# Second feature half in float32 with its low part by GpSimd, token weights by GpSimd, in the linear-attention stage of a two-layer decoder

## The chip, the cores and the metric

The kernel runs on one core of a Trainium2 chip. The metric is device microseconds of one execution. Three runs of the kernel before gave a median of 2445.98 us (2445.26 to 2450.11).

## The reference

Two decoder layers are computed on `x` (16 batch elements, 56 tokens, 256 features) with a context of 1500 tokens per batch element. Each layer is mixing, cross attention and an expert network, each followed by an addition and a layer norm. The change lies in the first cross attention, which is linear: there is no softmax over the 1500 context tokens. Per batch element and per head pair

```
k   = ctx @ Wk + bk                     # 1500 x 256
v   = ctx @ Wv                          # 1500 x 256
f   = relu(k_head @ Wkf)                # features, 64 per head, 16 heads: 1500 x 1024
kv  = sum over tokens of  f * mask * [v, 1]
out = relu(q_head @ Wqf) @ kv[v] / (relu(q_head @ Wqf) @ kv[1] + eps)
```

The mask is one weight per token. Matmuls in bfloat16 on split numbers carry the float32 precision: a float32 number is kept as a high bfloat16 part and a low part, the number minus the high part.

## The kernel before

One program goes through six stages; the first, `linear_layers`, does the first layer's convolution mixing, the cross attention above and their norms. It takes about the first 649 us of the span. It is the only stage that the change touches.

**The loop.** The stage runs `SLOTS` = 192 slots. Slot `s` is tile `t` of batch element `i` (`i, t = divmod(s, 12)`), a tile being 125 context tokens; four tiles make a group `g` of 500 tokens. Each engine runs the same loop over the slots in its own queue, in an order written out by hand, and the engines meet only in semaphores. In a slot the following is done for its tile:

- *values*: TensorE 6 matmuls (L483), ScalarE the high part times the token's mask into `vb[..., 0:32]` (L668), VectorE the low part into `vb[..., 33:65]` (L773). Columns 32 and 65 of `vb` hold the token weights themselves, high and low.
- *features*, in two halves `c` = 0 and 1 of 512 columns, each in a bank of PSUM of its own (3 and 4): TensorE 4 matmuls (L493), ScalarE the relu into `fh` (L664), VectorE relu minus `fh` into `fl` (L780). TensorE may write a bank again when VectorE's low part of it is done (`f_ready`).
- *keys*, in odd slots only, for the group two ahead: TensorE 6 matmuls of 500 columns (L470), ScalarE the high part with the bias (L652), VectorE the low part (L768).
- *token weights*, in slot 1 of each batch element: ScalarE two operations of 125x96 (L676) for all its 12 tiles, once the batch element before has been summed up.
- *context*, in slots 3, 7 and 11, for a group of the next batch element: ScalarE the high part `ch` of 128x1000 (L660), GpSimd the low part `cl` (L408, `split`).
- *low keys*, in the same slots: GpSimd a tiny operation on itself (L415, the tick) and four DMA issues (L419) that bring the low keys into place. The high keys go over the DMA queue of SyncE.
- *state*: TensorE 16 matmuls (L506) that sum features times `vb` over the tokens, for the tile of the slot **before**, at the end of the slot. It needs that tile's feature and value parts, and in tile 0 also the token weights and that the sum before has been taken out (VectorE `state`, in slot 1).

Between keys and state, each slot has a piece of the rest of the stage, dealt out one per slot: the convolution (float32 matmuls in slots 17 to 34, one VectorE operation in slots 19 to 100, its output in 101 to 108, norms and turns up to 119) and then the queries (a period of nine slots each from 120 on).

The orders per slot that the prediction uses are: TensorE `values`, `features(0)`, `features(1)`, `keys`, `conv`, `query`, `state` of the slot before; ScalarE `values`, `features(0)`, `features(1)`, `keys`, token weights, `context`, `conv`, `query`; VectorE `state` of the batch element before (slot 1), `values`, `features(0)`, `features(1)`, `keys`, `conv`, `query`; GpSimd only norm powers, `split` and `low_keys`.

A later stage already reads high parts as the upper half of a float32 number (`upper`, the odd bfloat16 words of the buffer) and has GpSimd subtract it from the number (L1804); its matmuls load weights through such a view (L1889).

Of the kernel before, what the change touches and what calls it, by code (L numbers as in the profile page):

```python
# [13 lines left out]
F32 = mybir.dt.float32  # L14
BF16 = mybir.dt.bfloat16
ALU = mybir.AluOpType
# [44 lines left out]
class Env:  # L61
# [19 lines left out]
    def sb(self, ctx, name, shape, dt):  # L81
        return ctx.enter_context(self.nc.sbuf_tensor(name, shape, dt))
# [114 lines left out]
HPF = P  # L197
# [5 lines left out]
def linear_layers(env):  # L203
# [21 lines left out]
    with ExitStack() as ctx:  # L225
# [15 lines left out]
        vb = sb("vb", [TT, NTT, NPAIR, 66], BF16)  # L241
        fh = sb("fh", [TT, 2, 2, 512], BF16)
        fl = sb("fl", [TT, 2, 2, 512], BF16)
# [35 lines left out]
        wf_hi, wf_ready = sem("wf_hi"), sem("wf_ready")  # L279
        f_ps, f_hi, f_ready = sem("f_ps"), sem("f_hi"), sem("f_ready")  # L280
        m_ready = sem("m_ready")
        kv_ps, kv_own, kv_ready, bd_zero = sem("kv_ps"), sem("kv_own"), sem("kv_ready"), sem("bd_zero")

# [115 lines left out]
        def _(pool):  # L399
# [11 lines left out]
            def low_keys(i, g):  # L411
# [5 lines left out]
                for pair in range(4):  # L417
                    rows = slice(pair * PC, (pair + 1) * PC)
                    pool.dma_start(kk[2 * PC:3 * PC, g, pair, :, :], kl[rows, g, :, :]).then_inc(kl_ready[g], 16)  # L419

            def power(n, lo, hi, count):
                pool.wait_ge(n.var_ready, count)
                pool.tensor_tensor(env.rstd[:, lo:hi], env.var[:, lo:hi], env.minus_half[:, lo:hi],
                                   ALU.pow).then_inc(n.rstd_ready, 1)
# [13 lines left out]
            for s in range(SLOTS):  # L438
                i, t = divmod(s, NTT)
                if s == 4:  # L440
                    power(pre, 0, NT, 1)
# [21 lines left out]
        def _(pe):  # L463
# [22 lines left out]
            def features(i, t, c):  # L486
                g, j = t // GT, t % GT
                if j == 0 and c == 0:
                    pe.wait_ge(kk_ready[g], 16 * 8 * (i + 1))
                    pe.wait_ge(kl_ready[g], 16 * 4 * (i + 1))  # L490
                pe.wait_ge(f_ready, (i * NTT + t) * 2 + c + 1)
                for pair in range(4):
                    m = pe.matmul(ps[0:TT, F_BANK + c, pair * HPF:(pair + 1) * HPF],  # L493
                                  kk[:, g, pair, c, j * TT:(j + 1) * TT], wf[:, :], start=True, stop=True)
                m.then_inc(f_ps, 1)

            def state(i, t):
                pe.wait_ge(v_ready, i * NTT + t + 3)
                pe.wait_ge(f_ready, (i * NTT + t) * 2 + 2 + 2)
                if t == 0:  # L500
                    pe.wait_ge(m_ready, i + 1)
                    pe.wait_ge(kv_ready, i + 1)
                for p in range(NPAIR):
                    c, o, a = p // 4, (p % 4) * 66, (p % 4) * HPF
                    for f, w in ((fh, 66), (fl, 33)):
                        m = pe.matmul(ps[:, KV_BANK + c, o:o + w], f[:, t % 2, c, a:a + HPF], vb[:, t, p, 0:w],  # L506
                                      start=(t == 0 and p % 4 == 0 and w == 66), stop=(t == NTT - 1),
                                      skip_group_check=True)
                if t == NTT - 1:
                    m.then_inc(kv_ps, 1)  # L510

# [137 lines left out]
        def _(act):  # L649
# [12 lines left out]
            def features(i, t, c):  # L662
                act.wait_ge(f_ps, (i * NTT + t) * 2 + c + 1)
                act.activation(fh[:, t % 2, c, :], ps[0:TT, F_BANK + c, :], ACT.Relu).then_inc(f_hi, 1)  # L664

            def values(i, t):
                act.wait_ge(v_ps, i * NTT + t + 1 + NTT)
                act.activation(vb[:, t, :, 0:32], ps[0:TT, bank(t), 0:D].rearrange("p (a e) -> p a e", a=NPAIR),  # L668
                               ACT.Copy, scale=mask[:, i, t:t + 1]).then_inc(v_hi, 1)

            def weights_of_tokens(i):

                if i:
                    act.wait_ge(kv_ps, i)
                for lo, m in ((32, mh), (65, ml)):
                    n = act.activation(vb[:, :, :, lo], bcast(m[:, i, :], 2, NPAIR), ACT.Copy)  # L676
                n.then_inc(m_ready, 1)

# [42 lines left out]
            def query(s):  # L721
# [8 lines left out]
                if FIN + 4 <= s < FIN + 8:  # L730
                    for t in range(2 * (s - FIN - 4), min(2 * (s - FIN - 4) + 2, NT - 1)):
                        turned(t, fin)

            act.wait_ge(w_loaded, 96)
            act.activation(wh[:, :], w32[:, :], ACT.Copy).then_inc(w_own, 1)
# [10 lines left out]
            for s in range(SLOTS):  # L746
# [4 lines left out]
                if made(i, t):  # L751
                    keys(*made(i, t))
                if t == 1:
                    weights_of_tokens(i)
                if t % GT == GT - 1 and i + 1 < B:
# [7 lines left out]
        def _(v):  # L763
# [13 lines left out]

            def features(i, t, c):
                v.wait_ge(f_hi, (i * NTT + t) * 2 + c + 1)
                v.scalar_tensor_tensor(fl[:, t % 2, c, :], ps[0:TT, F_BANK + c, :], 0.0, fh[:, t % 2, c, :],  # L780
                                       ALU.max, ALU.subtract).then_inc(f_ready, 1)

            def state(i):

                v.wait_ge(kv_ps, i + 1)
                acc = ps[:, KV_BANK:KV_BANK + 2, 0:4 * 66].rearrange("p c (a w) -> p c a w", w=66)
# [119 lines left out]
            v.sem_inc(v_ready, 2)  # L906
            v.sem_inc(f_ready, 2)
            v.sem_inc(kv_ready, 1)
# [8 lines left out]
            for s in range(SLOTS):  # L917
# [3 lines left out]
                values(i, t)  # L921
                features(i, t, 0)
                features(i, t, 1)
                if made(i, t):
# [1362 lines left out]
```

## Time and profile before

| | |
|---|---|
| median of three runs | 2445.98 us |
| profiled execution, its time | 2453.75 us |
| its span, first to last instruction | 2451.8 us |
| TensorE busy (mean granted clock 0.948) | 2213.0 us, 90% |
| VectorE busy | 1572.3 us, 64% |
| GpSimd busy | 1513.4 us, 62% |
| ScalarE busy | 1185.8 us, 48% |

The shares are averages over six stages with different limits, so for a change in one stage the table only says where not to stop reading. In the profile's slices the first stage is the one in which VectorE is fuller and GpSimd emptier than later. TensorE's matmuls are pipelined and their ends modelled: a busy TensorE there is not TensorE at its peak.

### The profile page before, as it was taken

To read this page: it belongs to the slowest core of one execution; us is meant where nothing else is said; L and a number is where in the kernel's file an instruction comes from. 1 tells how busy PE (TensorE), PEld (TensorE's weight loads), DVE (VectorE), ACT (ScalarE), POOL (GpSimd) and SP (SyncE) were. 2 spreads that over 40 slices of the span, in tenths; PEclk is the share of its full clock that TensorE was granted. 3 is DMA by queue.
4 is the path that set the end of the run, shared out by engine and by line. 5 is a ranking of instruction groups with operands and counts; after the bars stand their busy time and mean duration, and the time that the engine had idled before them with its cause. 6 is when DMAs were issued, how large, how long until landed. Compare 5 with 4: busy or idle time off the path is not lost. (4 is left out here: it accounts for less than half of the span.)

```text
span 2451.8 us, 58475 instructions
## 1 busy us (share of the span) xinstructions
PE 2213.0 (90%) x24530; PEld 1722.7 (70%) x24530; DVE 1572.3 (64%) x3097; ACT 1185.8 (48%) x2108; POOL 1513.4 (62%) x1333
## 2 busy tenths in 40 slices
PE   5888888999696896969999999999999999977997
PEld 4666677777553464648888888888888888854553
DVE  4799988777545246846766666667666766623334
ACT  4767767767311332435555555555555555511111
POOL 5334434333152322369999999999999999921563
PEclk8999999999798877989999999999999999988998
DMA  6445455454241000020000000000000000011531
GB/s 172 138 135 165 122 166 159 112 162 125 66 122 59 1 1 1 1 74 27 27 27 27 27 24 5 27 27 27 27 27 27 27 27 2 2 35 38 162 115 33
DMA packets 91199, 156.17 MB, mean 64 GB/s; under 512 B 14662, under 2 KB 70691, under 8 KB 90683
## 3 DMA queue, kind: packets, MB, share of 16 engines
q1 hardware_dynamic: 84794, 140.14, 18.5%
q0 software_dynamic: 6144, 12.30, 2.0%
q8 instruction: 195, 3.19, 0.6%
q14 instruction: 66, 0.53, 0.1%
HBM read 89.94 MB, written 25.58 MB: 47 GB/s over the span
## 5 line engine op out<-in xcount | busy, mean ns | idle before, releaser
L2054 DVE SCALAR_TENSOR_TENSOR gc_s<-ps,gc_rk,gc_mask 128x224 f32<-128x224 f32 x768 | 304.8, 446 | 227.6 <-PE ps L1872 224.0
L408 POOL TENSOR_TENSOR ll_cl<-ll_c,ll_ch 128x1000 bf16<-128x1000 f32 x48 | 107.7, 2245 | 352.5 <-ACT ll_ch L660 352.5
L1793 POOL TENSOR_TENSOR gc_pl<-gc_s 128x896 bf16<-128x896 f32 x192 | 320.1, 1682 | 8.0 <-ACT gc_s L2000 7.9
L1989 ACT ACTIVATE x_chan<-ps,cols 128x512 f32<-128x512 f32 (+1 forms) x192 | 130.1, 678 | 348.5 <-PE ps L1838 348.4
L1889 PE MATMUL ps<-gc_vf,gc_s 128*112 128x129 bf16 x1536 | 285.9, 224 | 0.0
L1889 PE MATMUL ps<-gc_vf,gc_pl 128*112 128x129 bf16 x1536 | 283.6, 222 | 0.0
L1889 PE MATMUL ps<-gc_vl,gc_s 128*112 128x128 bf16 x1536 | 283.0, 219 | 0.0
L1850 PE MATMUL ps<-gc_wh,gc_chl 128*128 128x128 bf16 x3072 | 278.0, 219 | 0.2 <-ACT gc_kf L1990 0.2
L1850 PE MATMUL ps<-gc_wl,gc_chl 128*128 128x128 bf16 x1536 | 263.8, 219 | 0.0
L2000 ACT ACTIVATE gc_s<-gc_s 128x896 f32<-128x896 f32 x192 | 183.0, 953 | 146.6 <-DVE gc_s L2088 143.6
L780 DVE SCALAR_TENSOR_TENSOR ll_fl<-ps,ll_fh 125x512 bf16<-125x512 f32 x384 | 246.5, 683 | 4.6 <-ACT ll_fh L664 4.1
L1850 PEld LDWEIGHTS ps<-gc_wh,gc_chl 128*128 128x128 bf16 x3072 | 241.1, 98 | 7.1 <-ACT gc_kf L1990 0.6
L1872 PE MATMUL ps<-qbuf,gc_kf 128*128 128x224 bf16 x1536 | 242.0, 259 | 0.4 <-DVE gc_s L2054 0.4
L1838 PE MATMUL ps<-gc_chl,gc_wh 128*128 128x512 bf16 (+1 forms) x768 | 225.9, 376 | 17.5 <-POOL gc_vf L1777 17.5
L1782 POOL TENSOR_TENSOR gc_sql<-x_chan 128x512 bf16<-128x512 f32 (+1 forms) x192 | 196.5, 1023 | 66.0 <-ACT x_chan L1989 66.0
L664 ACT ACTIVATE ll_fh<-ps 125x512 bf16<-125x512 f32 x384 | 214.2, 597 | 33.4 <-PE ps L493 30.5
L2088 DVE TENSOR_TENSOR gc_s<-gc_s,ps 128x896 f32<-128x896 f32 x192 | 201.6, 1079 | 27.3 <-PE ps L1906 27.3
L2069 DVE TENSOR_TENSOR ps<-gc_s,ps 128x448 f32<-128x448 f32 x320 | 199.3, 623 | 8.8
L1889 PEld LDWEIGHTS ps<-gc_vl,gc_s 128*112 128x112 bf16 x1536 | 202.3, 132 | 0.0
L1889 PEld LDWEIGHTS ps<-gc_vf,gc_s 128*112 128x112 bf16 x1536 | 200.8, 131 | 0.0
L1804 POOL TENSOR_TENSOR gc_vl<-gc_vf 128x512 bf16<-128x512 f32 x192 | 200.0, 1042 | 0.0
L1889 PEld LDWEIGHTS ps<-gc_vf,gc_pl 128*112 128x112 bf16 x1536 | 199.2, 130 | 0.0
(252 smaller groups left out, 6080.5 us busy)
## 6 DMA issues: line engine op xcount, KB each, us to landing
ll_c<-in_ctx_t SPq DMA_DIRECT2D x48, 500.0 KB, 6.3
ll_kk<-ll_kh SPq DMA_DIRECT2D x384, 62.5 KB, 2.3
gc_chl<-ctx_split SPq DMA_DIRECT2D x32, 750.0 KB, 5.9
ll_kk<-ll_kl POOLq DMA_DIRECT2D x192, 62.5 KB, 2.2
ctx_split<-ll_ch SPq DMA_DIRECT2D x48, 250.0 KB, 5.9
ctx_split<-ll_cl SPq DMA_DIRECT2D x48, 250.0 KB, 6.1
e_wtb<-e_rows SPq DMA_DIRECT2D x24, 448.0 KB, 5.1
e_w<-in_w1b SPq DMA_DIRECT2D x8, 736.0 KB, 4.4
```

What stands on the lines that cost most here:

```text
L664: act.activation(fh[:, t % 2, c, :], ps[0:TT, F_BANK + c, :], ACT.Relu).then_inc(f_hi, 1)
L780: v.scalar_tensor_tensor(fl[:, t % 2, c, :], ps[0:TT, F_BANK + c, :], 0.0, fh[:, t % 2, c, :], ALU.max, ALU.subtract).then_inc(f_ready, 1)
L1782: pool.tensor_tensor(sql[:, group(g)], sq[:, group(g)], sqh[:, group(g)], ALU.subtract).then_inc(sq_ready, 1)
L1793: pool.tensor_tensor(pl[:, h, lo:hi, :], s[:, h, lo:hi, :], high_of(h, lo, hi, 0, QN), ALU.subtract).then_inc(p_ready, 1)
L1804: pool.tensor_tensor(vl[:, h, at, :], vf[:, h, at, 0:GD], vh[:, h, at, 0:GD], ALU.subtract).then_inc(v_ready, 1)
L1838: m = pe.matmul(ps[:, BANK[g % 2], 0:wide(g)], (wh, wl)[p1][:, 0, c, k * GD:(k + 1) * GD], chl[:, x, p2, c, group(g)], start=(n == 0), sto ...
L1850: m = pe.matmul(ps[:, BANK[(g + 1) % 2], t % GT * GD:(t % GT + 1) * GD], chl[:, x, p1, c, t * P:(t + 1) * P], (wh, wl)[p2][:, 1, c, k * GD ...
L1872: m = pe.matmul(ps[:, SC_BANK[j % 2], o:o + QN], (kh, kl)[p1][:, k % 2, t * P:(t + 1) * P], qbuf[:, b + 1, p2, k * QN:(k + 1) * QN], start ...
L1889: m = pe.matmul(ps[0:HQ, PV_BANK, f * 130:f * 130 + val.shape[-1]], part, val, start=(t == 0 and f == 0 and i == 0), stop=(t == NTT - 1), ...
L2054: m = v.scalar_tensor_tensor(s[:, k % 2, t, :].rearrange("p (a q) -> p a q", q=S), ps[:, SC_BANK[j % 2], o:o + QN].rearrange("p (a q) -> p ...
L2069: v.tensor_tensor(run, pair, run, ALU.max).then_inc(run_own, 1)
L2088: v.tensor_tensor(s[:, unit[1] % 2, at, :], s[:, unit[1] % 2, at, :], bcast(ps[:, MAX_BANK, 0:QN], 1, CT), ALU.subtract).then_inc(d_ready, 1)
```

## The change

`fh` keeps only the first half, and the second half's relu is written in float32 into `f32`. Its high part is no longer written at all: the state matmuls read it as the upper half of `f32`. Its low part is `f32` minus that upper half, done by GpSimd out of SBUF instead of VectorE out of PSUM. The bank of the second half is therefore free for TensorE when ScalarE has read it. The token weights are written by two GpSimd operations, multiplied by ones, ahead of the subtraction of slot 1. GpSimd's subtraction stands at the head of each slot's piece of its queue, before `split` and `low_keys` of the same slot. The semaphores are split by half, and `s_used` now counts every state instead of every twelfth.

```diff
-        fh = sb("fh", [TT, 2, 2, 512], BF16)
+        fh = sb("fh", [TT, 2, 512], BF16)
+        f32 = sb("f32", [TT, 2, 512], F32)
...
@@ GpSimd
+            def features(i, t):
+                n = i * NTT + t
+                pool.wait_ge(f_hi[1], n + 2)
+                if n >= 2:
+                    pool.wait_ge(s_used, n - 1)
+                pool.tensor_tensor(fl[:, t % 2, 1, :], f32[:, t % 2, :], upper(f32[:, t % 2, :]),
+                                   ALU.subtract).then_inc(f_ready[1], 1)
+
+            def weights_of_tokens(i):
+
+                if i:
+                    pool.wait_ge(s_used, i * NTT)
+                for lo, m in ((32, mh), (65, ml)):
+                    n = pool.tensor_tensor(vb[:, :, :, lo], bcast(m[:, i, :], 2, NPAIR),
+                                           env.ones[0:TT, 0:NTT * NPAIR].rearrange("p (t a) -> p t a", a=NPAIR), ALU.mult)
+                n.then_inc(m_ready, 1)
...
                 i, t = divmod(s, NTT)
+                if t == 1:
+                    weights_of_tokens(i)
+                features(i, t)
...
@@ TensorE
-                pe.wait_ge(f_ready, (i * NTT + t) * 2 + c + 1)
+                if c:
+                    pe.wait_ge(f_hi[1], i * NTT + t + 1)
+                else:
+                    pe.wait_ge(f_ready[0], i * NTT + t + 1)
...
             def state(i, t):
                 pe.wait_ge(v_ready, i * NTT + t + 3)
-                pe.wait_ge(f_ready, (i * NTT + t) * 2 + 2 + 2)
+                pe.wait_ge(f_ready[0], i * NTT + t + 2)
+                pe.wait_ge(f_ready[1], i * NTT + t + 1)
...
-                    for f, w in ((fh, 66), (fl, 33)):
-                        m = pe.matmul(ps[:, KV_BANK + c, o:o + w], f[:, t % 2, c, a:a + HPF], vb[:, t, p, 0:w],
+                    high = upper(f32[:, t % 2, a:a + HPF]) if c else fh[:, t % 2, a:a + HPF]
+                    for f, w in ((high, 66), (fl[:, t % 2, c, a:a + HPF], 33)):
+                        m = pe.matmul(ps[:, KV_BANK + c, o:o + w], f, vb[:, t, p, 0:w],
...
-                if t == NTT - 1:
-                    m.then_inc(kv_ps, 1)
+                m.then_inc(s_used, 1)
...
@@ ScalarE
-                act.activation(fh[:, t % 2, c, :], ps[0:TT, F_BANK + c, :], ACT.Relu).then_inc(f_hi, 1)
+                n = i * NTT + t
+                act.wait_ge(f_ps[c], n + 1)
+                if n >= 2:
+                    act.wait_ge(s_used, n - 1)
+                act.activation((f32 if c else fh)[:, t % 2, :], ps[0:TT, F_BANK + c, :], ACT.Relu).then_inc(f_hi[c], 1)
...
-                if t == 1:
-                    weights_of_tokens(i)
...
@@ VectorE
-                features(i, t, 0)
-                features(i, t, 1)
+                features(i, t)
```

## Rows read from the trace of the kernel before

**Rows 1.** Stretches: busy us of PE, PEld, DVE, ACT, POOL; clock; DMA share.

```profile
300.00:400.00 100.00, 86.63 (x1105) 69.62 (x1104) 89.37 (x179) 70.22 (x131) 40.88 (x53) 0.98 0.54 155
```

**Rows 2.** Groups and lines: busy us, mean ns, or min/median/max ns; last, idle.

```profile
L780 DVE SCALAR_TENSOR_TENSOR ll_fl<-ps,ll_fh 125x512 bf16<-125x512 f32 x384 | 246.5, 683 | 4.6 <-ACT ll_fh L664 4.1
...
L714 ACT ACTIVATE ll_qf<-ps x16: 587/597/922, 417.1 to 627.8; 128x512 f32<-128x512 f32 x16
...
L1889 PEld LDWEIGHTS ps<-gc_vf,gc_s 128*112 128x112 bf16 x1536 | 200.8, 131 | 0.0
L1889 PEld LDWEIGHTS ps<-gc_vf,gc_pl 128*112 128x112 bf16 x1536 | 199.2, 130 | 0.0
```

**Rows 3.** Timeline of ScalarE: start us, length, engine, line; keys copies and weights.

```profile
42.95 0.68 ACT L652 ACTIVATE ll_kh<-ps,cols 128x500 bf16<-128x500 f32 x1 [0.74 <-PE ps L470]
...
329.54 0.68 ACT L652 ACTIVATE ll_kh<-ps,cols 128x500 bf16<-128x500 f32 x1 [0.67 <-PE ps L470]
...
334.76 0.68 ACT L652 ACTIVATE ll_kh<-ps,cols 128x500 bf16<-128x500 f32 x1 [0.67 <-PE ps L470]
...
340.33 0.68 ACT L652 ACTIVATE ll_kh<-ps,cols 128x500 bf16<-128x500 f32 x1 [0.67 <-PE ps L470]
...
341.08 0.87 ACT L676 ACTIVATE ll_vb<-ll_ml 125x96 bf16<-125x96 bf16 x1
...
347.62 0.68 ACT L652 ACTIVATE ll_kh<-ps,cols 128x500 bf16<-128x500 f32 x1 [0.67 <-PE ps L470]
...
603.59 0.68 ACT L652 ACTIVATE ll_kh<-ps,cols 128x500 bf16<-128x500 f32 x1 [0.28 <-PE ps L470]
...
621.83 0.68 ACT L652 ACTIVATE ll_kh<-ps,cols 128x500 bf16<-128x500 f32 x1 [0.28 <-PE ps L470]
```

**Rows 4.** Timeline of TensorE: matmuls, in brackets the idle time before and releaser.

```profile
133.20 1.72 PE L533 MATMUL ps<-x_chan,ll_w_in 128*128 128x448 f32 x4
...
300.42 0.63 PE L493 MATMUL ps<-ll_wf,ll_kk 96*125 96x128 bf16 x8
300.89 0.20 PE L506 MATMUL ps<-ll_vb,ll_fh 125*128 125x66 bf16 x1
...
306.94 0.19 PE L506 MATMUL ps<-ll_vb,ll_fh 125*128 125x66 bf16 x1 [1.91 <-DVE ll_fl L780]
...
337.99 0.44 PE L493 MATMUL ps<-ll_wf,ll_kk 96*125 96x128 bf16 x4 [0.54 <-DVE ll_fl L780]
...
338.87 0.38 PE L470 MATMUL ps<-ll_ch,ll_wh 128*128 128x500 bf16 x1
...
342.21 0.19 PE L506 MATMUL ps<-ll_vb,ll_fh 125*128 125x66 bf16 x1 [1.91 <-ACT ll_vb L676]
```

**Rows 5.** Waits of TensorE, 30 to 650 us: total us, times, longest us.

```profile
PE ps L506 <- ACT ll_vb L676: 18.2, 11, 1.9
```

**Rows 6.** GpSimd's subtraction of an upper half, and a small operation: min/median/max ns.

```profile
L1804 POOL TENSOR_TENSOR gc_vl<-gc_vf x192: 1037/1042/1046, 1075.1 to 2153.8; 128x512 bf16<-128x512 f32 x192
...
L432 POOL TENSOR_TENSOR ll_ml<-ll_mask,ll_mh x1: 544/544/544, 18.2 to 18.2; 125x192 bf16<-125x192 f32 x1
```

**Rows 7.** Timeline of GpSimd: split (L408), DMA issues (L419), a norm's power (L423).

```profile
46.81 2.00 POOL L419 DMA_DIRECT2D ll_kk<-ll_kl  x4
48.84 1.67 POOL L423 TENSOR_TENSOR rstd<-var,minus_half 128x8 f32<-128x8 f32 x1
...
109.67 2.90 POOL L408 TENSOR_TENSOR ll_cl<-ll_c,ll_ch 128x1000 bf16<-128x1000 f32 x1 [7.21 <-ACT ll_ch L660]
...
336.44 2.08 POOL L408 TENSOR_TENSOR ll_cl<-ll_c,ll_ch 128x1000 bf16<-128x1000 f32 x1 [6.61 <-ACT ll_ch L660]
...
338.62 2.00 POOL L419 DMA_DIRECT2D ll_kk<-ll_kl  x4
```

**Rows 8.** Timeline of VectorE beside a split.

```profile
140.51 2.38 DVE L818 TENSOR_SCALAR ll_uc<-ll_up,cols 128x1024 f32<-128x1024 f32 x1
```

**Rows 9.** One microsecond after a stall, columns as in rows 1.

```profile
308.00:309.00 1.00, 1.00 (x11) 1.00 (x10) 0.01 (x1) 0.52 (x2) 0.00 (x0) 0.50 0.92 308
```

More of the change, by code:

```diff
@@ L279, in linear_layers @@
         wf_hi, wf_ready = sem("wf_hi"), sem("wf_ready")
-        f_ps, f_hi, f_ready = sem("f_ps"), sem("f_hi"), sem("f_ready")
-        m_ready = sem("m_ready")
-        kv_ps, kv_own, kv_ready, bd_zero = sem("kv_ps"), sem("kv_own"), sem("kv_ready"), sem("bd_zero")
+        f_ps, f_hi, f_ready = [[sem(f"{n}{c}") for c in range(2)] for n in ("f_ps", "f_hi", "f_ready")]
+        m_ready, s_used = sem("m_ready"), sem("s_used")
+        kv_own, kv_ready, bd_zero = sem("kv_own"), sem("kv_ready"), sem("bd_zero")
         zeroed, x_loaded, small_loaded = sem("zeroed"), sem("x_loaded"), sem("small_loaded")
@@ L494, in features @@
                                   kk[:, g, pair, c, j * TT:(j + 1) * TT], wf[:, :], start=True, stop=True)
-                m.then_inc(f_ps, 1)
+                m.then_inc(f_ps[c], 1)
             def state(i, t):
                 pe.wait_ge(v_ready, i * NTT + t + 3)
-                pe.wait_ge(f_ready, (i * NTT + t) * 2 + 2 + 2)
+                pe.wait_ge(f_ready[0], i * NTT + t + 2)
+                pe.wait_ge(f_ready[1], i * NTT + t + 1)
                 if t == 0:
@@ L662, in features @@
             def features(i, t, c):
-                act.wait_ge(f_ps, (i * NTT + t) * 2 + c + 1)
-                act.activation(fh[:, t % 2, c, :], ps[0:TT, F_BANK + c, :], ACT.Relu).then_inc(f_hi, 1)
+                n = i * NTT + t
[3 more added lines that the diff above has]
+                act.activation((f32 if c else fh)[:, t % 2, :], ps[0:TT, F_BANK + c, :], ACT.Relu).then_inc(f_hi[c], 1)
             def values(i, t):
@@ L669, in values @@
                                ACT.Copy, scale=mask[:, i, t:t + 1]).then_inc(v_hi, 1)
[L671 to L677, printed above, removed]
             def conv(s):
@@ L732, in query @@
                         turned(t, fin)
+            act.sem_inc(f_hi[1], 1)
             act.wait_ge(w_loaded, 96)
@@ L776, in values, with features @@
                                        ALU.mult, ALU.subtract).then_inc(v_ready, 1)
[L778 to L781, printed above, removed]
+            def features(i, t):
+                v.wait_ge(f_hi[0], i * NTT + t + 1)
+                v.scalar_tensor_tensor(fl[:, t % 2, 0, :], ps[0:TT, F_BANK, :], 0.0, fh[:, t % 2, :],
+                                       ALU.max, ALU.subtract).then_inc(f_ready[0], 1)
             def state(i):
-                v.wait_ge(kv_ps, i + 1)
+                v.wait_ge(s_used, (i + 1) * NTT)
                 acc = ps[:, KV_BANK:KV_BANK + 2, 0:4 * 66].rearrange("p c (a w) -> p c a w", w=66)
@@ L906, in _ @@
             v.sem_inc(v_ready, 2)
-            v.sem_inc(f_ready, 2)
+            v.sem_inc(f_ready[0], 1)
             v.sem_inc(kv_ready, 1)
```

## The prediction

> **What bounds the kernel now.** I read the page's busy shares and slices first, then a table of stretches, the groups by line, the waits, and last the timelines of the four engines over two tiles. The change lies wholly in the first stage (linear layers, 0 to about 649 us of the 2451.8 us span); what follows it is untouched and only shifts. The stage is a loop of 192 slots, one tile of 125 tokens each, on average 3.2 us long. In 300 to 400 us TensorE is busy 86.6 of 100 us, VectorE 89.4, ScalarE 70.2 and GpSimd 40.9 [rows 1]. That reads as "VectorE is full, GpSimd is empty", and the change moves 192 operations of 683 ns [rows 2] from the one to the other. But no engine here works without gaps: what sets the slot is a ring of waits, so I read which wait ends last at each turn of the ring.
>
> The ring turns once per two slots, since keys are made in odd slots only. I use ScalarE's copy of the keys in the odd slots as its clock. In the quiet part these copies start at 329.54, 334.76, 340.33 and 347.62 [rows 3]: pairs of 5.22, 5.57 and 7.29 us. There are 44 intervals of four slots (two pairs) between the copies at 42.95 and at 603.59, 560.64 us together, 12.74 on average [rows 3]; 14 of them cross from one batch element to the next (I call them boundaries), 30 don't.
>
> Two stalls of TensorE repeat. In every odd slot the second feature matmuls wait for VectorE's second low half: from the start of the first four at 337.99 to the keys at 338.87 it is 0.88 us, where the same eight matmuls with nothing to wait for take 0.47 (300.42 to 300.89) [rows 4]. So 0.41 us per pair hang on the half that is moved. And at each boundary TensorE waits 1.91 us before the state matmuls at 342.21, for ScalarE's token weights, which end at 341.95 [rows 3, 4]; 11 of these waits, 18.2 us, stand under their own releaser [rows 5], four more are put down to VectorE, as the one at 306.94 [rows 4], though it had long been done there.
>
> **The change part by part.**
>
> *Second low half off VectorE, second bank freed by ScalarE.* VectorE loses 0.6 us a slot. TensorE's second feature matmuls then wait for ScalarE alone, which is done before VectorE's first low half, so the 0.41 us per pair go. ScalarE writes float32 instead of bfloat16, and TensorE loads the second half's weights through a strided view. The same function writing 128x512 float32 takes 597 ns at the median, and weights loaded from an upper half take 131 ns where packed ones take 130, both with 112 columns [rows 2]: I give both edits nothing. A tenth more on ScalarE, 0.06 us a slot, would still lie in its 30% idle time [rows 1].
>
> *The same subtraction on GpSimd.* The trace has this very operation: float32 minus its own upper half into bfloat16, 128x512, 1042 ns, 192 times [rows 6]. Four of them per four slots are 4.2 us, and with the rest of GpSimd's work 8.5 of some 12: by busy time it fits easily. By order it does not. In slots 3, 7 and 11 GpSimd's queue has, behind this slot's subtraction, the context split, the tick and four DMA issues, and the next slot's subtraction stands behind those. The split waits for ScalarE's context copy, which follows the keys copy, and starts 1.68 us after the latter (334.76 to 336.44); split, tick and issues end at 340.62 [rows 3, 7]. That issues hold GpSimd is seen at 46.81: four of them last until 48.81 and the next operation starts at 48.84 [rows 7]. So the subtraction of slot 4 (8, 0) begins 5.86 us after the keys copy of the slot before and ends at 6.90.
>
> Who waits for it: TensorE's state matmuls of that slot, which stand in its queue after the next slot's keys. Without the 0.41 the next keys copy comes 5.57 - 0.41 = 5.16 after the first and TensorE is through with the keys some 0.2 earlier, at about 4.95. With 0.26 from an end to TensorE's start (341.95 to 342.21 [rows 3, 4]) it starts at 7.16: a new stall of about 2.2 us, behind which all of the next slot is queued. From a stall's end to the keys copy two slots on the trace has 342.21 to 347.62, 5.41 us [rows 3, 4]; with 0.41 off it is 5.00. Four slots then take 7.16 + 5.00 = 12.16 us, where the quiet stretch has 5.57 + 5.2 = 10.8 now.
>
> *Token weights off ScalarE.* Two GpSimd operations of 125x96. The trace has 125x192 in 544 ns and 125x512 in 1042 [rows 6]; on that line 96 elements are about 0.36 us, 0.72 for both; between a fixed part alone (0.2 each) and the 544 of twice the size, 0.4 to 1.1. They stand behind the subtraction of slot 0, itself behind split and issues, so at a boundary the state starts 7.16 + 0.72 = 7.88 after the keys copy: the stall of 1.91 is not removed, it becomes about 2.9. Four slots: 7.88 + 5.00 = 12.88, against 5.57 + 7.29 = 12.86 now.
>
> *The sum over the 44 intervals.* 30 x 12.16 + 14 x 12.88 = 545.1 us, 15.5 under the 560.6 of before. Onto this bare ring comes what it leaves out:
> - GpSimd stretched by VectorE. Beside wide two-input VectorE operations the split takes 2.90 (at 109.67) instead of 2.08 [rows 7]. Some 20 intervals lie in the convolution's wide part; I take 0.6 each, +12 (bounds 0 and 20 x 1.23 = 25, where split and subtraction both stretch as at 109.67).
> - Float32 matmuls of the convolution and the queries in the slot after the stall: one of the convolution takes 1.72 us (133.20 [rows 4]), the queries' are mostly half that; 0.3 us of each hides behind VectorE. Three intervals at 1.2, three at 0.55 and 14 at 0.3, and two wide starts of VectorE, together +11.
> - A gain of the new stall: it swallows delays that now count. At 140.51 a VectorE operation of 128x1024 is stretched to 2.38 us [rows 8], GpSimd's split running beside it; such collisions lengthen at least four intervals by 1 to 3 us now and lie inside the new stall; the bare ring already leaves them out.
> So the 44 intervals end at +7.5. The ends: the first boundary has no split ahead of it and loses its stall and twice 0.41 (-2.7); the last one, 18.24 us from 603.59 to 621.83 [rows 3], holds two stalls at present, -3.5; two powers on GpSimd (1.67 us at 48.84 [rows 7]) now stand ahead of a subtraction, +2.5. Together -3.7.
> - The clock. After the stall of 1.91 us at 306.94 the granted clock is 0.50 in 308 to 309, the lower level of 1.2 GHz [rows 4, 9]; such a boundary pair takes 0.79 longer than one without. It follows 4 of the 15 boundary stalls. There will be about 15 boundary stalls and 16 of 2 us in the quiet stretch (with query work in the slot they are shorter): 31 x 4/15 x 0.79 = +6.5.
>
> Sum 7.5 - 3.7 + 6.5 = +10. Against the profiled execution (2453.75 us, of which 2451.8 are the span) that is 2464; the median of the runs shown is 2445.98, 7.8 lower, and I add to that: **2456 us**.
>
> The Trainium skill (GPSIMD Engine Reference, section "Engine selection") advises against ordinary two-input arithmetic on GpSimd, at about twice VectorE's time. The rows give 1042 against 683 ns, a ratio of 1.5 [rows 2, 6], so the measurement is milder. An estimate by that page, 1366 ns, would end each chain 0.32 later, 45 x 0.32 = 14 us more, 2470.
>
> **The rivals.**
> *GpSimd's issues don't hold what follows* (not slower). For it: spans on GpSimd are rough. Against it: 48.81 to 48.84 [rows 7]. Then the chain is 2.0 us shorter, the subtraction is ready when TensorE comes, the 0.41 per pair is gained twice in 30 intervals (25 us) and some 1.8 in each of 15 boundaries (27): 2446 - 52 = 2394. It decides from a chain of 4.95 us down; in between each 0.1 us shorter gives 4.5 us back, so 0.2 us less than I read already makes no difference, 2446.
> *The clock falls after every stall* (much slower). For it: TensorE would idle 2 of 12 us throughout. Against it: 11 of 15 stalls left no mark. 45 x 0.79 = 36 instead of 6.5: 2486.
> *GpSimd stretched everywhere*, as at 109.67: 45 x 1.23 = 55 instead of 12: 2499. Against it: the split is 2.08 in the quiet stretch.
>
> **How the numbers follow.** The ring as summed: 0.55 (2440 to 2475 by its own unknowns: 0.38 slower, 0.12 no change, 0.05 faster). A chain shorter than read, up to the free queue: 0.25 (0.19 faster, 0.06 no change). Clock 0.12, stretching 0.08, both slower. Slower 0.58, no change 0.18, faster 0.24, where 0.2% (5 us) is about what a measurement of this kernel can tell. The range leaves out the free queue's end and the stretching's: 2425 to 2488.
>
> **What would show it.** In the profile after, right: TensorE's state line waits 2 to 3 us for GpSimd's subtraction in slots 5, 9 and 1, three times per batch element; the second feature matmuls follow the first without a gap; VectorE idle grows to a third of the quiet stretch; keys copies alternate 5.2 and 7.0 us. Wrong: subtractions of slots 4, 8, 0 that start before the four issues end; state matmuls that wait less than 1 us; quiet pairs that stay under 5 us on average. A granted clock at the lower level behind most stalls speaks for the second rival, subtractions of 1.4 us for the third.

## The result, and the profile after

The changed kernel takes 2501.39 us (median of four runs, 2497.12 to 2507.05), the kernel before in the same job 2445.62 (2443.79 to 2450.11): a ratio of 1.0227, interval 1.0201 to 1.0253. It is 55.8 us slower; the forecast was 10 us slower, and 2501 lies above the range of 2425 to 2488. The profiled execution took 2503.4 us, its span is 2501.6, 49.8 longer than the span before.

Where the time went is read from one table. Three stretches are cut at the same copies of the keys in both kernels: 8 groups of four slots, then the 16 groups beside which VectorE works on the convolution's taps, then 20 with query work. Columns as in [rows 1]: start and end, length, busy us of PE, PEld, DVE, ACT and POOL, granted clock, DMA share and GB/s. The kernel before:

```profile
42.95:154.41 111.46, 99.64 (x1127) 73.01 (x1123) 93.60 (x160) 79.64 (x152) 39.50 (x49) 0.97 0.42 122
154.41:347.62 193.21, 160.26 (x2119) 124.78 (x2116) 178.67 (x321) 138.44 (x253) 77.61 (x96) 0.98 0.54 154
347.62:603.59 255.97, 237.29 (x3123) 198.21 (x3119) 200.40 (x388) 183.98 (x354) 93.27 (x129) 0.99 0.49 139
```

The changed kernel:

```profile
38.75:154.75 116.00, 99.52 (x1127) 73.69 (x1124) 82.53 (x127) 77.14 (x149) 78.65 (x86) 0.96 0.43 123
154.75:389.60 234.85, 176.50 (x2119) 144.49 (x2116) 170.21 (x257) 128.74 (x241) 156.25 (x173) 0.86 0.46 129
389.60:654.48 264.88, 239.62 (x3123) 199.92 (x3120) 158.03 (x307) 176.78 (x343) 180.40 (x222) 0.97 0.47 133
```

The stretches grow by 4.5, 41.6 and 8.9 us, 55.1 together; what stands ahead of them (-4.2), the last interval of keys copies (18.24 us before, 14.24 after, -4.0) and all that follows it to the end of the span (+2.9) give 5.3 back. Three quarters lie in the middle. There GpSimd's busy time doubles (77.61 to 156.25), VectorE's falls, no engine is full, and the granted clock is 0.86 where it was 0.98. An engine that is 67% busy and yet sets the time does so by the order of its work, which the timelines show. GpSimd after, over one new stall (start us, length, engine and line; in brackets the idle time before, and who ended it):

```profile
349.78 2.18 POOL L409 TENSOR_TENSOR ll_cl<-ll_c,ll_ch 128x1000 bf16<-128x1000 f32 x1 [0.86 <-ACT ll_ch L685]
351.93 0.45 POOL L416 TENSOR_TENSOR ll_tick<-ones 128x1 f32<-128x1 f32 x1
352.32 2.03 POOL L420 DMA_DIRECT2D ll_kk<-ll_kl  x4
354.37 2.26 POOL L427 TENSOR_TENSOR ll_fl<-ll_f 125x512 bf16<-125x512 f32 x2
```

ScalarE's keys copies around it:

```profile
348.10 0.68 ACT L677 ACTIVATE ll_kh<-ps,cols 128x500 bf16<-128x500 f32 x1 [0.30 <-PE ps L491]
353.49 0.68 ACT L677 ACTIVATE ll_kh<-ps,cols 128x500 bf16<-128x500 f32 x1 [0.60 <-PE ps L491]
361.76 0.68 ACT L677 ACTIVATE ll_kh<-ps,cols 128x500 bf16<-128x500 f32 x1 [0.29 <-PE ps L491]
```

TensorE's state matmuls at the batch boundary before it, and in it:

```profile
341.24 0.21 PE L532 MATMUL ps<-ll_vb,ll_fh 125*128 125x66 bf16 x1 [3.70 <-POOL ll_vb L435]
...
355.57 0.19 PE L532 MATMUL ps<-ll_vb,ll_fh 125*128 125x66 bf16 x1 [2.11 <-POOL ll_fl L427]
```

Split, tick, four issues, and only at 354.37 the subtraction of the next slot's tile (two of them stand back to back under one row): the state matmuls wait 2.11 us for it, and where the token weights stand behind it too, 3.70. From 30 to 720 us, TensorE's longest waits are (us in total, times, longest):

```profile
PE ps L532 <- POOL ll_fl L427: 39.9, 28, 2.6
...
PE ps L532 <- POOL ll_vb L435: 34.8, 13, 5.2
...
PE ps L517 <- DVE ll_fl L799: 26.6, 39, 2.4
```

In the place of the 18.2 us of [rows 5], and of the like waits put down to VectorE, stand 74.7 us of waits for GpSimd. The chain is the one that was predicted. What is left to explain is why four slots took so much longer than its sum.

### The profile page after: what moved, and what is told of

It is laid out like the page before. It is cut to its first block and busy times, and to the rows that moved or that the text cites. A ratio compares the mean times of both kernels' runs of the same rounds, so it can differ in the third digit from the quotient of the medians.

```text
span 2501.6 us, 59046 instructions
## 1 busy us (share of the span) xinstructions
PE 2227.1 (89%) x24530; PEld 1741.9 (70%) x24530; DVE 1504.3 (60%) x2905; ACT 1163.9 (47%) x2076; POOL 1737.4 (69%) x1557
## 5 line engine op out<-in xcount | busy, mean ns | idle before, releaser
L427 POOL TENSOR_TENSOR ll_fl<-ll_f 125x512 bf16<-125x512 f32 x192 | 207.1, 1085 | 180.1 <-ACT ll_f L692 179.0
L1822 POOL TENSOR_TENSOR gc_vl<-gc_vf 128x512 bf16<-128x512 f32 x192 | 200.1, 1042 | 0.0
L1890 PE MATMUL ps<-qbuf,gc_kl 128*128 128x224 bf16 x768 | 198.7, 259 | 0.0
L1817 POOL TENSOR_TENSOR gc_kl<-gc_kf 128x512 bf16<-128x512 f32 (+1 forms) x192 | 196.5, 1023 | 0.0
```

The source lines that it names most:

```text
L427: pool.tensor_tensor(fl[:, t % 2, 1, :], f32[:, t % 2, :], upper(f32[:, t % 2, :]), ALU.subtract).then_inc(f_ready[1], 1)
L1817: pool.tensor_tensor(kl[:, h, group(g)], kf[:, h, group(g)], kh[:, h, group(g)], ALU.subtract).then_inc(k_ready, 1)
L1822: pool.tensor_tensor(vl[:, h, at, :], vf[:, h, at, 0:GD], vh[:, h, at, 0:GD], ALU.subtract).then_inc(v_ready, 1)
L1890: m = pe.matmul(ps[:, SC_BANK[j % 2], o:o + QN], (kh, kl)[p1][:, k % 2, t * P:(t + 1) * P], qbuf[:, b + 1, p2, k * QN:(k + 1) * QN], start ...
```

## The experiments

The ratios below are to the kernel before as it ran beside each group of experiments: 2447.85 us (the first four), 2449.86 (the next four) and 2448.65 (the last two), 2 to 4 us above the 2445.62 beside the result. A difference from the changed kernel's 2501.39 is uncertain by that much.

The main theory (O in the expectations): GpSimd's order makes the stall, and the stall lets TensorE's clock fall and GpSimd's chain be stretched beside the taps. The rival (W): the operations themselves cost more, ScalarE's float32 write, weight loads through a strided view, GpSimd's arithmetic; the order is then beside the point. Rows of the changed kernel already speak on W (busy us, mean ns; idle before):

```profile
L692 ACT ACTIVATE ll_f<-ps 125x512 f32<-125x512 f32 x192 | 114.9, 599 | 0.0
L692 ACT ACTIVATE ll_fh<-ps 125x512 bf16<-125x512 f32 x192 | 114.0, 594 | 27.7 <-PE ps L517 25.8
L532 PEld LDWEIGHTS ps<-ll_vb,ll_fh 125*128 125x128 bf16 x768 | 59.6, 101 | 97.8 <-issue 91.7 <-DVE ll_vb L792 2.1
L532 PEld LDWEIGHTS ps<-ll_vb,ll_f 125*128 125x128 bf16 x768 | 53.3, 101 | 0.0
L427 POOL TENSOR_TENSOR ll_fl<-ll_f 125x512 bf16<-125x512 f32 x192 | 207.1, 1085 | 180.1 <-ACT ll_f L692 179.0
```

599 ns against 594 for the wider write, 101 against 101 for the strided weights, 1085 for the subtraction that [rows 6] had at 1042.

**Low keys two slots later.** GpSimd's tick and issues leave the queue ahead of the subtraction of slots 4, 8 and 0.

```diff
-                    if g == 0:
-                        low_keys(i, 2)
-                    elif i + 1 < B:
-                        low_keys(i + 1, g - 1)
+                if t % GT == 1 and s > 1:
+                    j, g = divmod(s - 2, NTT)
+                    g //= GT
+                    if g == 0:
+                        low_keys(j, 2)
+                    elif j + 1 < B:
+                        low_keys(j + 1, g - 1)
```

> The tick and the four DMA issues of the low keys are put off by two slots on GpSimd (behind the subtraction of slots 5, 9 and 1 instead of ahead of that of slots 4, 8 and 0); nothing else differs from the changed kernel. Theory O (the order in GpSimd's queue makes the stall, and the stall brings the clock down): the subtraction is ready 4.9 us after the keys copy instead of 7.1, TensorE comes at about 5.0, so ordinary groups have no stall and take 10.0 to 10.3 us in the quiet stretch (13.4 to 14.3 in the changed kernel); at the boundary the weights end at 6.6, a stall of 1.6. Time 2390 to 2415. Theory W (the work itself costs it: float32 write, strided weights, GpSimd's operations beside VectorE's): the same operations stand in the program, so 2480 or more.

Measured: 2439.64 us, ratio 0.997 (0.9957 to 0.9984). Some 62 us go with the order of five instructions per group alone, so W falls. The expected 2390 to 2415 was missed all the same, as another wait took part of the place:

```profile
306.77 0.65 PE L520 MATMUL ps<-ll_wf,ll_kk 96*125 96x128 bf16 x8 [2.47 <-issue]
```

That is TensorE's timeline; "issue" means that the profile shows no releaser. By their order the features of slot 4 at a boundary wait for low keys, which are now issued in slot 1: 11 such waits of 20.9 us together. The stretch ahead of it, columns as above:

```profile
301.00:304.00 3.00, 2.82 (x36) 2.08 (x36) 2.56 (x5) 2.24 (x4) 2.07 (x2) 1.00 1.07 309
```

DMA carries 309 GB/s there, with context loads and stores among it, and between 154 and 650 us the low keys land 3.5 us after their issue (median) instead of 2.2. That the wait is for them is read from the order; the best kernel below, where slot 11's low keys are issued in their old place again, has no such row.

**Token weights back on ScalarE**, the rest of the change kept.

```diff
@@ GpSimd
-                if t == 1:
-                    weights_of_tokens(i)
                 features(i, t)
@@ ScalarE, after keys
+                if t == 1:
+                    weights_of_tokens(i)
```

> The changed kernel with the token weights written by ScalarE again, where they stood before (behind the keys of slot 1); the second half's subtraction stays on GpSimd. If the weights on GpSimd cost what the trace shows (two of 0.8 us behind the subtraction, stretched in the convolution's part, and a longer stall with a longer time at the lower clock): about 1.1 to 2.5 us in each of 14 boundaries, 2465 to 2480. If they are as cheap as predicted (0.72 us): 2490 to 2495. If the weights carried the whole loss: 2446 or less.

Measured: 2486.9 us, ratio 1.0161 (1.0142 to 1.0179). 14.5 us go, 10.0 of them beside the taps: the 16 groups take 224.9 (152.40 to 377.29) for 234.85, and the pairs at the last two boundaries there 8.41 and 8.07 for 10.52 and 9.14, no longer than ordinary ones. The value lies between what was expected: the weights cost more than their own duration.

**Only the token weights moved**, in the kernel before.

```diff
@@ GpSimd
+                if t == 1:
+                    weights_of_tokens(i)
@@ ScalarE
-                if t == 1:
-                    weights_of_tokens(i)
```

> The kernel before with only the token weights moved to GpSimd (at the head of slot 1 of its queue); the second half's low part stays on VectorE. Theory O: GpSimd is free of its issues 5.9 us after the keys copy of slot 11 and the two operations of 0.8 us end at 7.5 in the quiet stretch, where ScalarE ended at 7.4 to 7.2: no change, 2440 to 2456, a little slower where the convolution stretches GpSimd. If the weights carried a large part of the loss by themselves: 2470 or more.

Measured: 2440.81 us, ratio 0.9971 (0.9959 to 0.9983). The same move that costs 14.5 us behind the subtraction gains 7 without the subtraction, so the two parts of the change do not add up. Beside the taps it gains nothing: GpSimd's weights come there with a stall of 1.65 to 2.91 us in place of 1.91, and the 16 groups take 193.6. In the query part the first two stalls are 1.00 and 0.30, where the kernel before has 1.91 and 1.02.

**The stall filled with useless matmuls.** In 18 slots, the 16 stalls of the middle stretch among them, TensorE works through what was its idle time; what the matmuls write is not read.

```diff
+                if t % GT == 1 and 36 < s < 109:
+                    if t == 1:
+                        pe.wait_ge(kv_ready, i + 1)
+                    for n in range(34 if t == 1 else 20):
+                        pe.matmul(ps[:, KV_BANK, 264:512], wh[:, 0:P], wh[:, 0:248], start=False, stop=True,
+                                  skip_group_check=True)
                 if s:
                     state(*divmod(s - 1, NTT))
```

> The changed kernel with matmuls of no use (into unused columns of the state's bank, 20 of 248 columns in slots 5 and 9, 34 in slot 1, in slots 37 to 108 only) ahead of the state matmuls, so that TensorE works where it stalled. The output does not change. Theory C (about 18 us of the loss is TensorE at its lower clock behind the stalls of this stretch): the state's end to the next keys copy falls from 6.2 to 5.05 us in the 16 groups of the stretch, time 2480 to 2486. If the clock is no cause: the time stays at 2501 or rises, since 16 x 2 to 3.5 us of matmuls only replace waiting.

Measured: 2479.92 us, ratio 1.0129 (1.0113 to 1.0145). More work, and 21.5 us less time. The same 16 groups in this kernel:

```profile
153.41:369.49 216.08, 197.22 (x2522) 158.66 (x2519) 168.63 (x257) 129.10 (x240) 156.29 (x173) 1.00 0.48 139
```

The granted clock is 1.00 and the stretch 18.8 us shorter than the 234.85 of the changed kernel. Behind the first stall the next keys copy comes 5.04 us later (164.69 to 169.73) where it took 7.41. So the fallen clock cost 18.8 us here: shown, as nothing else was changed.

**The taps left out of both kernels.** VectorE's 62 multiply-adds of the convolution are not done. Once in the changed kernel, once in the one before:

```diff
-                if TAP <= s < GATE:
+                if TAP <= s < TAP:
```

> The changed kernel with the convolution's 62 tap operations of VectorE left out (the first layer's mixing is then wrong). Theory P (VectorE's operations with two inputs from SBUF stretch GpSimd's chain, about 14 us in slots 37 to 99): from a keys copy to the state of the next slot but one 7.1 us in every ordinary group and 8.2 at every boundary of the stretch, 7.1 to 8.5 and 8.3 to 11.3 with the taps; the time 2485 to 2490, 12 to 16 less than the changed kernel. If the stretch is none of VectorE's: unchanged chain lengths, 2500.

> The kernel before without the same 62 taps. VectorE is then far from full in slots 37 to 99; if it were VectorE's fullness that set the time there, as its busy share says, groups fall well under 10.8 us and the time to 2420 or less. By the ring of waits, ordinary groups only go from 10.8 to 11.8 us down to 10.8: some 8 us, 2436 to 2440.

Measured: 2481.67 us after (ratio 1.0127, 1.0107 to 1.0147), 2447.2 before (0.9989, 0.9974 to 1.0004). In the kernel before, VectorE's busy share of the 16 groups falls from 92% to 77% (144.57 of 187.25 us), and its time does not change measurably. The 16 groups, from trace to trace, are 6.0 us shorter: ordinary groups that took up to 11.79 us (168.81 to 180.60) beside the taps now take 10.79 and 10.80 (290.15 to 300.94, 313.81 to 324.61), as the last ones before did (329.54 to 340.33), and none goes below. So the taps cost some us where they are wide, but a full VectorE was not the bound. The ring's estimate was 8 us and 2436 to 2440; the trace nearly has the 8, the median of the time is 7 us above the estimate. The changed kernel gains 20 us, a little more than expected, 18.0 of them in the 16 groups (216.86 us, 154.99 to 371.85). GpSimd's operations of the middle groups in the changed kernel (count; busy us, mean ns):

```profile
L427 POOL TENSOR_TENSOR ll_fl<-ll_f 125x512 bf16<-125x512 f32 x65 | 72.1, 1117 | 64.4 <-ACT ll_f L692 64.1
L409 POOL TENSOR_TENSOR ll_cl<-ll_c,ll_ch 128x1000 bf16<-128x1000 f32 x16 | 37.9, 2367 | 15.0 <-ACT ll_ch L685 15.0
...
L416 POOL TENSOR_TENSOR ll_tick<-ones 128x1 f32<-128x1 f32 x16 | 9.8, 613 | 0.0
L435 POOL TENSOR_TENSOR ll_vb<-ll_mh,ones 125x96 bf16<-125x96 bf16 x6 | 6.2, 1031 | 0.0
```

and without the taps:

```profile
L427 POOL TENSOR_TENSOR ll_fl<-ll_f 125x512 bf16<-125x512 f32 x65 | 68.0, 1054 | 62.7 <-ACT ll_f L692 62.4
L409 POOL TENSOR_TENSOR ll_cl<-ll_c,ll_ch 128x1000 bf16<-128x1000 f32 x16 | 34.2, 2137 | 14.4 <-ACT ll_ch L685 14.4
...
L416 POOL TENSOR_TENSOR ll_tick<-ones 128x1 f32<-128x1 f32 x16 | 4.5, 282 | 0.0
...
L435 POOL TENSOR_TENSOR ll_vb<-ll_mh,ones 125x96 bf16<-125x96 bf16 x6 | 4.2, 705 | 0.0
```

Every operation of the chain is stretched, on average the tick by 331 ns, this token-weights operation by 326, the split by 230 and the subtraction by 63. The means mix lengths. The tick takes 0.19 or 0.20 us without the taps but for two of 1.17 and 0.64; beside them it goes from 0.92 down to 0.22 (177.76 to 265.91), group by group, as the taps get narrower. The first such tick, GpSimd and then VectorE:

```profile
175.09 2.71 POOL L409 TENSOR_TENSOR ll_cl<-ll_c,ll_ch 128x1000 bf16<-128x1000 f32 x1 [1.35 <-ACT ll_ch L685]
177.76 0.92 POOL L416 TENSOR_TENSOR ll_tick<-ones 128x1 f32<-128x1 f32 x1
...
176.77 1.87 DVE L874 SCALAR_TENSOR_TENSOR ll_y<-ll_uc,cols,ll_y 128x784 f32<-128x784 f32 x1
```

The tick starts when the split is over and ends at 178.68, where the tap ends (178.64); the next two end so as well (193.11 and 193.06, 207.11 and 207.06). So the tick lasts until the tap is over. Without the taps a new stall ends 7.1 us after the keys copy in every ordinary group and 8.2 at every boundary of the 16, but for two of the groups (10.5 at the first boundary, 7.53 in one ordinary group).

**Two ways to mend it that fell short.** First the low keys one slot later, behind the subtraction of slots 4, 8 and 0, and the token weights on ScalarE ahead of the keys:

```diff
+                if t % GT == 0 and s:
+                    j, g = divmod(s - 1, NTT)
+                    g //= GT
                     if g == 0:
-                        low_keys(i, 2)
-                    elif i + 1 < B:
-                        low_keys(i + 1, g - 1)
+                        low_keys(j, 2)
+                    elif j + 1 < B:
+                        low_keys(j + 1, g - 1)
...
```

> The changed kernel with the tick and the issues of the low keys put off by one slot only (behind the subtraction of slots 4, 8 and 0), so that they are sent before the burst of context loads and stores at the start of a batch element, and with the token weights on ScalarE again, but ahead of the keys of slot 1. Theory O: no stall of TensorE for GpSimd is left, neither in ordinary groups nor at the boundary; groups of 10 to 10.5 us in the quiet stretch; the waits for low keys that the two-slot version had (20.9 us in 11 waits) go too. 2395 to 2415. If the low keys still meet the burst: 2415 to 2430. Theory W (the operations themselves): 2440 or more.

Measured: 2445.71 us, ratio 0.9988 (0.9975 to 1.0001), well above what was expected. GpSimd and TensorE there:

```profile
323.69 1.30 POOL L427 TENSOR_TENSOR ll_fl<-ll_f 125x512 bf16<-125x512 f32 x1
325.09 2.00 POOL L420 DMA_DIRECT2D ll_kk<-ll_kl  x4
327.11 2.05 POOL L427 TENSOR_TENSOR ll_fl<-ll_f 125x512 bf16<-125x512 f32 x2
...
328.31 0.19 PE L533 MATMUL ps<-ll_vb,ll_fh 125*128 125x66 bf16 x1 [1.42 <-POOL ll_fl L427]
```

The stall moved by one tile: now the subtraction of slot 5 (327.11) stands behind the issues. Then the first tile of each group was given back to VectorE, the low keys left where the change has them, the token weights again on ScalarE ahead of the keys:

```diff
@@ GpSimd
-                features(i, t)
+                if t % GT:
+                    features(i, t)
@@ VectorE
+                if t % GT == 0:
...
+                    v.tensor_tensor(fl[:, t % 2, 1, :], f32[:, t % 2, :], upper(f32[:, t % 2, :]),
+                                    ALU.subtract).then_inc(f_first, 1)
...
```

> The changed kernel with GpSimd's order untouched, but the subtraction of the first tile of each group (slots 4, 8, 0) done by VectorE from the same float32 buffer (48 of 192 subtractions), and the token weights on ScalarE ahead of the keys of slot 1. Theory O: what costs is only that these 48 stand behind split and issues; VectorE ends them some 3.6 to 4.5 us after the keys copy, before TensorE comes at 5.0; no stall, 2395 to 2415. Theory W (float32 write, strided weights and three quarters of GpSimd's subtractions still there): 2470 or more.

Measured: 2435.12 us, ratio 0.9934 (0.9919 to 0.9949), 20 us over the upper end of what was expected. The subtraction of the group's second tile is still 0.67 us late in the quiet groups (the state matmuls at 314.50). Both expectations forgot the operation that comes next in the queue. In the second of these kernels that is a part of the miss only: TensorE's state matmuls wait 11.2 us for GpSimd's subtraction in all, and what the rest of the 20 us is was not taken apart.

**What beats both.** Low keys of slots 3 and 7 two slots later, those of slot 11 in their old place (so that they don't meet the burst that the first experiment met), only slot 0's subtraction on VectorE, token weights on ScalarE ahead of the keys:

```diff
@@ GpSimd
+                if t:
+                    features(i, t)
...
+                        if g == 2:
+                            low_keys(i + 1, 1)
+                if t in (5, 9):
+                    if t == 5:
                         low_keys(i, 2)
                     elif i + 1 < B:
-                        low_keys(i + 1, g - 1)
+                        low_keys(i + 1, 0)
...
```

> The changed kernel put together from what the runs showed: the low keys of slots 3 and 7 are sent two slots later, those of slot 11 stay where they are (ahead of the burst); the subtraction of slot 0 alone is done by VectorE; the token weights are on ScalarE ahead of the keys of slot 1. Theory O: ordinary groups of the quiet stretch at 10.1 to 10.3 us (10.6 to 10.9 with only the first tile on VectorE), boundaries at 10.8 to 11.3; the queries' part, where TensorE itself is full, as before. 2420 to 2432.

Measured: 2420.91 us, ratio 0.9892 (0.9877 to 0.9907), the time as expected. Of the last three groups beside the taps, 10.14 (305.41 to 315.55) and the boundary's 11.04 lie where they were expected, 10.99 (294.42 to 305.41) above. The 16 groups:

```profile
144.06:326.59 182.53, 153.75 (x2119) 119.29 (x2115) 164.16 (x263) 134.42 (x252) 138.63 (x155) 1.00 0.57 159
```

10.7 us less than the 193.21 of before, and the clock at 1.00. How much of it needs GpSimd at all, the last run tells: the kernel before, with nothing but ScalarE's token weights ahead of its keys.

```diff
-                if made(i, t):
-                    keys(*made(i, t))
                 if t == 1:
                     weights_of_tokens(i)
+                if made(i, t):
+                    keys(*made(i, t))
```

> The kernel before with one thing moved: ScalarE writes the token weights ahead of the keys of slot 1 instead of behind them; nothing is on GpSimd that was not. If the boundary's wait for the weights (1.9 us, 15 times, and the lower clock behind some) can be had without GpSimd: groups at the boundary at 11.3 to 11.6 us in the quiet stretch instead of 12.9, time 2425 to 2434. If ScalarE's 1.1 us ahead of the keys only shifts the wait to the keys: 2440 to 2450.

Measured: 2434.26 us, ratio 0.994 (0.9924 to 0.9957), at the upper end of what was expected. The boundary's stall of 1.91 us [rows 4] is 0.56 (332.32). So about half of the gain of the best kernel comes from two lines moved ahead of two others.

## Why the prediction was right and wrong

**The bound, right.** The prediction said that VectorE is full but a ring of waits sets the slot. Leaving the taps out of the kernel before showed it: VectorE lost a fifth of its work in the stretch (178.67 to 144.57 us), no ordinary group fell below 10.79 us, and the stretch gave 6 us.

**The order in GpSimd's queue, right.** The rival of issues that hold nothing up fell: 354.37 follows 352.32 + 2.03. An ordinary chain was put at 7.16 us from keys copy to the stall's end and 5.00 from there to the keys copy two slots on; where neither taps nor the clock disturb it, the trace without taps has 7.10 (294.67 to 301.77) and 5.04 (301.77 to 306.81). Of the 0.41 per pair most goes: the second feature matmuls follow the first in one row of eight, a pair without a stall takes 5.30 (306.81 to 312.11) instead of 5.57, and the time behind a stall 5.04 instead of 5.41.

**The token weights, sized too small.** The two operations of 125x96 were put at 0.72 us from an operation of twice the size. The line through 544 ns at 192 columns and 1042 at 512 gives 0.39 at 96, not 0.36, so 0.79 for both; that line does not hold either. Undisturbed, the boundary chain is 8.18 (318.93 to 327.11 without taps), 1.08 above the ordinary one: 14 x 0.36 = 5 us.

**The stretching by VectorE, sized too small and at too few operations.** In the 16 middle groups the chains (each from a keys copy to the end of the next stall for GpSimd) take 134.5 us, where 10 x 7.13 + 6 x 8.19 = 120.4 would be undisturbed: +14.1 us, against 16 x 0.6 = 9.6 in the sum. Without the taps the same 16 chains take 122.7, so 11.8 of the 14.1 are the taps'; the other 2.3 stand mainly in the first group, and their cause stays open. The sum stretched the split alone, from [rows 7]; the runs without taps show that the tick and the token weights stretch too. VectorE pays in turn: its taps of 128x784 went from 1144 to 1656 ns,

```profile
L855 DVE SCALAR_TENSOR_TENSOR ll_y<-ll_uc,cols,ll_y 128x784 f32<-128x784 f32 x4 | 4.6, 1144 | 0.0
```

before, and

```profile
L874 DVE SCALAR_TENSOR_TENSOR ll_y<-ll_uc,cols,ll_y 128x784 f32<-128x784 f32 x4 | 6.6, 1656 | 0.0
L799 DVE SCALAR_TENSOR_TENSOR ll_fl<-ps,ll_fh 125x512 bf16<-125x512 f32 x192 | 132.1, 688 | 8.8 <-ACT ll_fh L692 7.2
```

after, while its low half that reads PSUM, in the last row, stays at 688 where [rows 2] have 683. The Trainium skill (GPSIMD Engine Reference, section "Specifications") says that GpSimd shares its SBUF interfaces with VectorE and contends with instructions of two SBUF inputs there; by that rule the taps must suffer and the PSUM operation not, and the trace agrees.

**The clock, the step that failed.** The sum took 31 stalls, of which 4 in 15 lose 0.79 us: 6.5 us. The rival "the clock falls after every stall", 36 us, had 0.12. Measured in the middle groups: from the stall's end to the next keys copy 100.3 us in 16 groups, where 16 x 5.04 = 80.6 are undisturbed, +19.7; the fill gave 18.8 of it back. In 14 of 16 groups the time behind the stall is longer than 5.05. Three stretches behind a stall in the changed kernel, the first undisturbed (columns as above):

```profile
504.91:509.96 5.05, 4.87 (x74) 3.94 (x75) 3.14 (x9) 3.01 (x7) 1.88 (x3) 1.00 0.99 293
...
341.24:348.10 6.86, 6.86 (x74) 6.18 (x75) 3.66 (x5) 2.96 (x7) 1.76 (x3) 0.64 1.03 349
355.57:361.76 6.19, 6.19 (x74) 5.51 (x75) 3.71 (x6) 2.96 (x7) 2.32 (x3) 0.72 0.01 3
```

The same 74 matmuls take 5.05 us at full clock, 6.19 at a mean of 0.72 and 6.86 at 0.64: a part of each is spent at the lower of the two levels, 1.2 GHz. So both factors of the term were off: the share of stalls (14 of 16, not 4 of 15), which came from stalls of 1.91 us and was carried over to longer and more frequent ones, and the price (1.1 us ordinary, 1.8 at a boundary, not 0.79). That the new stalls are longer does not by itself explain the share: without the taps an ordinary stall is 1.84 us, and at first every one of them is followed by a longer stretch too.

**The account of the middle.** 10 x (7.13 + 5.04) + 6 x (8.19 + 5.04) = 201.1, which is 7.9 above the 193.21 of before; with 14.1 for stretching and 19.7 for the clock 234.9. It must meet the measured 234.85, as the last two terms are read from the same timelines. By the prediction's terms it was 10 x 12.16 + 6 x 12.88 = 198.9 and 9.6 for stretching, and even with all of the 6.5 for the clock put here only +21.8 where +41.6 came.

**The query part, sized too small.** Its 20 groups were to take 14 x 12.16 + 6 x 12.88 and some 6 for float32 matmuls, 253; they took 264.9. From the timelines: in 15 groups with a wait for GpSimd the time behind the stall is 0.53 above 5.05 on average, 0.3 was allowed (517.06 to 522.65 is 5.59, the queries' matmuls among it); five groups without such a wait, one of them a boundary, take 66.3 where 4 x 12.16 + 12.88 = 61.5 and 0.3 each were summed, 63.0; the rest are boundary chains of 8.19 and two long chains. The clock explains little of it: two of those five groups have 0.88 and 0.78, but in 14 of the 15 times behind a stall it is 1.00, as here:

```profile
529.74:536.27 6.53, 6.53 (x106) 5.74 (x107) 3.01 (x5) 2.90 (x7) 2.08 (x3) 1.00 0.02 3
```

TensorE is busy throughout with 106 matmuls, where 74 took the 5.05 above: more matmuls, not slower ones, fill the time there. That the queries alone explain the rest was not tried. The first eight groups missed by about as much (some 106 expected, 116.0 measured), with the convolution's float32 matmuls in most (the 1.72 us given for one of these is a row of four matmuls [rows 4]); no run takes these groups apart.

**The ends, right in sign and about in size**: -4.2 and -4.0 for the -2.7 and -3.5 of the first and the last boundary. The +2.9 behind them is no test of the +2.5 for the two powers: it is a difference over 1830 us, most of it work that the change does not touch, and both powers run earlier, at 45.66 and 425.46 us of the changed kernel.

**The whole miss.** By the trace the sum was 40 us short (+10 for +49.8). The clock in the middle is the largest term that an experiment shows, 13.2 (19.7 for the 6.5 of the whole sum); 4.5 are the stretching and 2.2 the chains of the middle. Some 10 in the first eight groups and 11.4 in the query part, together about half, have no experiment of their own; the ends give 1.6 back.

**Other rivals.** Stretching everywhere (2499) comes closest to the time by accident: undisturbed chains exist throughout the query part. The free queue (2394) fell. The estimate of 1366 ns per subtraction by the Trainium skill (GPSIMD Engine Reference, section "Engine selection") is refuted by 1085, though its time, 2470, was nearer to the measured one than 2456. In the best kernel VectorE does 16 of these very subtractions, 676 ns at the fastest and 810 at the median.

**What stays open** is what decides whether a stall brings the clock down. The changed kernel without taps has stalls of like length of both outcomes. Its state matmuls:

```profile
274.22 0.19 PE L532 MATMUL ps<-ll_vb,ll_fh 125*128 125x66 bf16 x1 [2.27 <-POOL ll_fl L427]
288.60 0.22 PE L532 MATMUL ps<-ll_vb,ll_fh 125*128 125x66 bf16 x1 [2.92 <-POOL ll_vb L435]
...
327.11 0.19 PE L532 MATMUL ps<-ll_vb,ll_fh 125*128 125x66 bf16 x1 [2.92 <-POOL ll_vb L435]
```

After 274.22 and after 288.60 the next keys copy comes 6.20 and 6.07 us later; after 327.11, behind the same 2.92, it comes 5.05 later. From 301.77 to 356 no stall of this kernel leaves a mark, before that all from 178.71 on do. In the query part of the changed kernel 1 of 15 stalls does (477.84 to 484.04, 6.20 us at a clock of 0.72).

## What to carry to other kernels

Busy shares say whether work fits on an engine; its order in that engine's queue says when it is done, so before an operation is moved, write down what stands ahead of it in the new queue and who waits behind it, and do the same for the next operation as well, onto which the stall moves when the first one is mended. Price an idle TensorE by more than its idle time: here 2 to 5 us of it were followed by matmuls that took 1.1 to 1.8 us longer in 14 of 16 cases in one stretch (and in 1 of 15 in another), and useless matmuls in the gap gave 18.8 us back. Look first for what a swap within the old queue brings: two lines gave 0.6%, where the whole change lost 2.3%.

## What the runs showed of the hardware that was not expected

A GpSimd operation on one column (the tick) takes 0.18 to 0.20 us in most groups without taps, in the kernel before as in the changed one, and up to 0.92 beside taps, until the tap is over: contention is dear for the smallest operations too. Two GpSimd operations of 125x96, strided and broadcast, take 0.62 and 0.74 us undisturbed, where 125x192 packed took 0.544 [rows 6]: time did not go by the number of elements. And a stall of 2.92 us cost TensorE's clock something at one place and nothing at another of the same kernel.
